# Output-projection bias of three attention stages: from a GpSimd add on the residual to a one-row TensorE matmul, with GpSimd's wait for the weights taken out

## What was changed

The bias is no longer loaded to 128 partitions but as one row, `bor`. `out` follows its matmul with a second one, of one contraction row: the constant row of ones times `bor`, accumulated into the same PSUM. GpSimd's add and its semaphore are gone, and VectorE waits for the load of the residual itself. GpSimd no longer waits for the weights at the start of a stage; this line stood in all four attention stages, that without a bias too.

```diff
-        bob = sb("bob", [P, D])
+        bor = sb("bor", [1, D])
...
             if bo is not None:
-                load_w(bob[:], bo.rearrange("(a d) -> a d", a=1).to_broadcast([P, D]))
+                load_w(bor[:], bo.rearrange("(a d) -> a d", a=1))
...
-                pe.matmul(bankM[:, 0:D], oT[:], w[:, 3, :], start=True, stop=True).then_inc(s_y.sem, 1)
+                ins = pe.matmul(bankM[:, 0:D], oT[:], w[:, 3, :], start=True, stop=(bo is None))
+                if bo is not None:
+                    ins = pe.matmul(bankM[:, 0:D], ones_row[:], bor[:], start=False, stop=True)
+                ins.then_inc(s_y.sem, 1)
...
-            def add_residual(v, ch, b, lm, loaded, biased):
+            def add_residual(v, ch, b, lm, loaded):
                 v.wait_ge(s_y.sem, s_y.at(b + 1))
-                if lm % GB == 0 and bo is None:
+                if lm % GB == 0:
                     v.wait_ge(s_xr[lm // GB].sem, loaded)
-                if lm % GB == 0 and bo is not None:
-                    v.wait_ge(s_xb.sem, s_xb.at(biased))
...
         @block.gpsimd
         def _(pool):
-            pool.wait_ge(s_w.sem, 16 * NW)
-            pool.sem_inc(s_step, 1)
             ins = pool.memset(vB[:], 0.0)
...
-                if c == 1 and lb % GB == 0 and bo is not None and live(1):
-                    t, l = (i, 0) if lb else (i - 1, 1)
-                    pool.wait_ge(s_xr[l].sem, (t + 1) * 16)
-                    pool.sem_inc(s_step, 1)
-                    pool.tensor_tensor(xr[:, l], xr[:, l], bob[:].unsqueeze(1).to_broadcast([P, GB, D]), ALU.add).then_inc(s_xb.sem, 1)
```

More of the change, by code:

```diff
@@ L178, in attention @@
         s_y = sem("y"); s_r = sem("residual"); s_v = sem("var"); s_pw = sem("pow"); s_xo = sem("x_done") if normed else s_r
-        s_xb = sem("residual_biased"); s_store = sem("stored"); s_bq = sem("q_bias_scaled"); s_dve = nc.alloc_semaphore(f"{tag}_dve_done")
+        s_store = sem("stored"); s_bq = sem("q_bias_scaled"); s_dve = nc.alloc_semaphore(f"{tag}_dve_done")
         s_pool = nc.alloc_semaphore(f"{tag}_pool_chain")
@@ L759, in step @@
                 if c == 3 and live(4):
-                    t, lm = i + (lb - 4) // 8, (lb - 4) % 8
-                    add_residual(v, ch, b - 4, lm, (t + 1) * 16, 2 * t + lm // GB + 1)
+                    add_residual(v, ch, b - 4, (lb - 4) % 8, (i + (lb - 4) // 8 + 1) * 16)
             def prologue(v, ch):
```

## The computation

```python
def _L1_xattn_ref(v, k, q, wq_w, wq_b, wk_w, wk_b, wv_w, wv_b, wo_w, wo_b):
    ...
    out = jnp.einsum('bhqk,bhkd->bhqd', attn, vh)
    out = out.transpose(0, 2, 1, 3).reshape(B, S, D_MODEL)
    return out @ wo_w + wo_b
# _L0_xattn_ref: ... return out @ wo_k + wo_b
# _L0_ffn_ref:   ... x = x + (o @ wo + bo), then the experts
# _L1_attn_ref:  ... return out @ Wo.T, no bias
x = _layernorm(x + stage(x))
```

## The kernel as it stood

| what | value |
|---|---|
| time, median of 3 runs | 5574.14 us (5571.02 to 5577.15) |
| profiled execution: its own time, its span | 5577.15 us, 5575.1 us |
| DVE busy | 4512.3 us (81%) |
| PE busy | 4029.1 us (72%) |
| POOL busy | 3140.3 us (56%) |
| ACT busy | 2779.2 us (50%) |
| bias add on POOL, L874, `x_` | x32, 44.8 us, mean 1398 ns |
| bias add on POOL, L874, `f_` | x16, 20.3 us, mean 1267 ns |

### Profiler output for the unedited kernel

How to read it: one execution, slowest core, us unless ns; L and a number is a source line. 1 busy time by engine, 2 the same in 40 slices (tenths; PEclk the granted TensorE clock), 3 DMA queues, 4 the chain that set the end, 5 groups by cost and what they waited for, 6 DMA issues and landing times. The chain is left out here.

```text
span 5575.1 us, 103824 instructions
## 1 busy us (share of the span) xinstructions
PE 4029.1 (72%) x29177; PEld 2314.7 (42%) x29180; DVE 4512.3 (81%) x8773; ACT 2779.2 (50%) x6405; POOL 3140.3 (56%) x3422
## 2 busy tenths in 40 slices
PE   5777778777777787774777748887283888689943
PEld 2333233332333333332455536666283666456621
DVE  5999999999999999996898877776246777667778
ACT  3545555455555554552677734445374455345434
POOL 6877777777777777775565643324544222233302
PEclk8999989988998999987888869997696888799965
DMA  2111111011101110111545526666115555366511
GB/s 82 65 52 48 67 67 67 36 65 67 66 33 67 67 67 36 65 65 28 100 87 86 94 55 107 112 110 166 48 60 118 96 101 95 67 114 119 104 40 30
DMA packets 320172, 420.38 MB, mean 75 GB/s; under 512 B 40000, under 2 KB 301712, under 8 KB 309136
## 3 DMA queue, kind: packets, MB, share of 16 engines
q1 hardware_dynamic: 315536, 408.35, 31.4%
q0 software_dynamic: 4352, 8.95, 0.5%
HBM read 307.65 MB, written 109.58 MB: 75 GB/s over the span
## 5 line engine op out<-in xcount | busy, mean ns | idle before, releaser
L2184 POOL TENSOR_TENSOR m_h<-m_dtu,m_Bb 128x512 f32<-128x512 f32 x1024 | 1589.5, 1582 | 229.3 <-PE bank L1819 223.1
L1819 PE MATMUL bank<-m_h,ident 128*128 128x512 f32 x2048 | 1211.3, 682 | 500.1 <-DVE m_h L2083 487.2
L1819 PEld LDWEIGHTS bank<-m_h,ident 128*128 128x128 f32 x2048 | 362.0, 206 | 1163.3 <-DVE m_h L2083 1014.9
L2077 DVE TENSOR_TENSOR_SCAN m_h<-m_dA,m_h 128x512 f32<-128x512 f32 x512 | 750.5, 1466 | 6.3 <-DVE m_sz L2010 6.3
L2083 DVE TENSOR_TENSOR m_h<-m_h,bank 128x512 f32<-128x512 f32 x1024 | 674.2, 659 | 5.2 <-issue 3.4
L2077 DVE TENSOR_TENSOR_SCAN m_h<-bank,m_h 128x512 f32<-128x512 f32 x512 | 621.3, 1214 | 27.9 <-DVE m_sz L2010 11.9
L1966 ACT ACTIVATE bank<-m_dt,m_A 128x512 f32<-128x512 f32 x512 | 352.3, 688 | 495.6 <-DVE m_h L2077 435.5
L1966 ACT ACTIVATE m_dA<-m_dt,m_A 128x512 f32<-128x512 f32 x512 | 367.2, 717 | 429.4 <-DVE m_h L2077 425.6
L516 ACT ACTIVATE x_sm<-x_sm,x_nm 128x77 f32<-128x77 f32 x1024 | 353.5, 349 | 113.3 <-DVE x_nm L679 112.9
L861 POOL TENSOR_TENSOR x_sm<-x_sm,x_gp 128x308 f32<-128x308 f32 x256 | 219.5, 860 | 132.3 <-ACT x_sm L516 132.3
L377 PE MATMUL bank<-ident,x_sm 128*77 128x128 f32 x1024 | 195.9, 322 | 134.5 <-DVE x_pT L702 121.5
(11 more groups left out here) (422 smaller groups left out, 10560.0 us busy)
## 6 DMA issues: line engine op xcount, KB each, us to landing
m_Bb<-m_B SPq DMA_DIRECT2D x32, 4096.0 KB, 12.0
x_Ks<-x_k_parts SPq DMA_DIRECT2D x32, 462.0 KB
x_q_parts<-x_qp SPq DMA_DIRECT2D x32, 384.0 KB, 4.0
x_Qs<-x_q_parts SPq DMA_DIRECT2D x32, 384.0 KB
f_Ks<-f_k_parts SPq DMA_DIRECT2D x16, 768.0 KB
a_Ks<-a_k_parts SPq DMA_DIRECT2D x16, 768.0 KB
x_xp<-x_stage SPq DMA_DIRECT2D x32, 256.0 KB
x_Qs<-x_q_parts SPq DMA_DIRECT2D x32, 256.0 KB
```

The costliest lines, as they stand in the source:

```text
L1819: pe.matmul(banks[4 + c], ident[:], h[:, k % RING, :], start=(s == 0), stop=(s == NS - 1)).then_inc(s_ya.sem, 1)
L2077: v.tensor_tensor_scan(h[:, k % RING, :], decays[k % AHEAD], h[:, k % RING, :], 0.0, ALU.mult, ALU.add).then_inc(s_h.sem, 1)
L2184: pool.tensor_tensor(h[:, k % RING, :], dtu[:, d, c, :], Bb[:, d, s, :], ALU.mult).then_inc(s_dB.sem, 1)
```

## Timing with the edit

Run time went up by 1.2%.

The changed kernel takes 5638.97 us (median of 4 runs, 5631.46 to 5650.88) against 5575.65 us for the kernel before on the same chip: ratio 1.0116, 95% interval 1.0097 to 1.0136. It is slower by 63 us. The profiled executions span 5630.9 us and 5575.1 us, 55.8 us apart, and this is where those lie. A "start" runs from VectorE's first memset of a stage to TensorE's first scores, a "loop" from there to the last residual or norm operation on VectorE; all are differences of start times in the two traces.

The account below looks back on a forecast made before the run. It took x0 as bound by VectorE and TensorE as busy 85 and 89% in f0 and x1. Sum: 5574 - 18 (starts) + 23 (loops) - 6 (GpSimd's adds), about 5573 us; likeliest 5570, range 5553 to 5586.

Parts of the forecast that it names:

- the cost put on the loops: Steady loops of x0, f0 and x1: TensorE's 192 added float32 matmuls add 23 us, as 3, 10 and 10.
- The starts: Stage starts: without GpSimd's wait for weights, 6 us saved each in x0, f0, x1, almost nothing in a1; 18 us.
- The size of one bias matmul: TensorE, behind the projection: two more passes add about 0.22 us, 14 us in each of three stages.
- x0 bound by VectorE: Loop of attention stage x0: VectorE bounds it, so TensorE's added matmuls cost only 3 us.
- x1: Loop of attention stage x1: TensorE is busy 89% of the stretch, so the added matmuls cost 10 us.
- f0: Loop of attention stage f0: TensorE busy 85%, its transposition of maxima waits for the later residual add; 10 us added.
- GpSimd's adds: 48 adds of about 1.3 us on GpSimd: removing them gives back some 6 us, most in x0.
- a1: Attention stage without output bias: almost nothing saved at its start, no cost put on its loop.

## Looking back

### Why the prediction was wrong

The forecast was no change or a little faster, 5570 us in a range of 5553 to 5586. Measured were 5639 against 5576 before. The main cause is the bias matmuls that TensorE got: the same kernel without them takes 5558.8 us, 80 us less. In the profiled executions about 47 us of this lie in the three loops that run them (x0 23.7, f0 4.4, x1 18.7), 22 us in the loop of `a1`, which runs none, and 9 us in the experts. The 22 us, and some 12 us that x1 got back, come from where the added instructions put the code behind them. Against all that stand 21 us gained at the starts of the stages. The step that failed is the cost put on the loops: 23 us for the three that run the bias matmul, and nothing for the stages behind it.

- **The starts, right.** The prediction said that the first cast of q is held back by GpSimd's memset, that the memset only waits for weights it doesn't need, and that 18 us would be saved in x0, f0 and x1 and nothing in a1. The cast fell from 7.83 to 1.15 us, the three starts became 7.1, 7.5 and 7.3 us shorter, a1's 1.1 us longer, and the old kernel with the wait alone removed was 21 us faster (5556.8 us, ratio 0.9969, 0.9955 to 0.9983). One premise had no support in the row cited for it: VectorE's memset of Ks had ended before GpSimd's began. It was true all the same; beside GpSimd's memset it took 4.17 us as before.
- **The size of one bias matmul, wrong.** It was put at 0.22 us, as two more passes in the shadow of the projection's. The traces show 0.32 us from the projection to the next matmul before and 0.84 after, so 0.5 us, more than twice the price. The step took the duration of one instruction group for its price in a stream: each float32 pass brings a weight load of its own, 182 ns with one contraction row as against 189 with 128, and the passes of the two matmuls follow each other 0.21 us apart. That the price goes by the passes is borne out by the bias matmul in bfloat16, one pass and one load: it adds 0.26 us.
- **x0 bound by VectorE, wrong.** VectorE was busy 90% of that loop, and the extra work on TensorE was charged 3 us. It cost 23.7 (605.2 us without the bias matmul, 628.9 with it), or 20 to 38 by all the kernels: 605 to 609 us in six without the bias matmul, 628.9 and 642.8 in two executions with the same float32 code. The two engines wait for each other within a sequence: VectorE's wait for scores went from 40.2 to 62.6 us. A busy share of 90% left the other engine on the path all the same. The clock goes with it: in four kernels without the bias matmul the mean granted clock in the loop of x0, in slices of 10 us, was 0.84 to 0.85, in three with it 0.80 to 0.82. Between the two levels of 1.2 and 2.4 GHz that is the lower one for 30 to 32% of the time and for 35 to 39%. The two executions with the same code had 0.82 and 0.80, so 14 us more came with a lower clock, at the same work. A bias matmul of one pass in bfloat16 took only 0.26 us a sequence in TensorE's order, and x0 still took 630.4 us, in the slowest of ten executions. Which of queueing and clock costs how much was not told apart, and why the clock falls stays open.
- **x1, wrong.** It was charged 10 us. 64 bias matmuls of 0.5 us are 32 us of TensorE's time. The difference to the kernel without bias matmuls is only 18.7 us (435.6 to 454.3), but the two have x1's code in different places. With x1's code starting at the same place the cost is nearly whole: moved by 192 instructions, as the bias matmuls ahead move it, the loop takes 424.1 us without and 454.3 with them, 30.2 us more; moved by 0 or 256 it takes 435.6 to 436.5 us without and 460.2 with them, about 24 us more.
- **f0, right in size.** It was charged 10 us. The loop took 515.6 and 517.3 us with the float32 bias matmul and 503.2 to 509.4 in three kernels without it that fetched as many instruction packets, 18: 6 to 14 us. (Against the kernel without any bias it is 4.4, but that one fetched 27 packets there.) TensorE had waited 34.7 us in this loop for the normalized output and had room.
- **GpSimd's adds, over-valued.** 6 us were to come back. x0's loop took 605.2 us without them and 607.2 to 609.0 with them, and the totals without the wait, with the adds (5556.8 us) and without add and bias (5558.8), don't differ. The second of these had nine more instruction packets in f0, so a gain of some 5 us there would not have shown.
- **a1, not foreseen at all.** The prediction took the effect of an edit to end with the stages that it edits. The added instructions moved TensorE's code in a1, whose loop then had instruction packets fetched while it ran: 36 in the stage for 19, and 44 us of waits without a releaser for 13. Its loop went from 564.3 to 583.1 us. That the place is the cause is shown from both sides: 192 instructions that only increment a semaphore nobody reads, put into the old kernel where TensorE is idle, make a1 591.4 us with 46 packets and the kernel 5588.3 us; 256 of them leave a1 at 560.1 us with 19 packets and the kernel at 5573.7 us. And 64 of them in the changed kernel (192 + 64 = 256) bring a1 back to 564.7 us.

  Packets are 16 KB (1.49 MB in 91). One turn of a1's loop has about 1,650 TensorE instructions in the built program (the trace has 1,504 matmuls and weight loads a turn). The Trainium skill, "Runtime: NRT & Kernel Launch", section "Instruction fetch mechanics", says that TensorE's instruction memory has 128 KiB and is refilled in blocks of 16 KiB, 256 instructions, and that a taken branch to a block outside the current window of two stalls on a fetch. The packet size agrees with the trace; the window of two does not, as before the change TensorE ran this loop, 6.4 blocks long by that size, for 310 us without one packet. A loop body of 6.4 blocks touches one block more or less by where it begins, and might fit or not by that; this is an inference, and no run here shows how many blocks are held.

  Nor is the place all there is: of the six kernels without the bias matmul, which have the same TensorE code up to the end of f0, three fetched a burst of nine packets in f0's loop and took 510 to 512 us for it, and three did not and took 503 to 509.
- **The experts**, +9.0 us, are open. 6.9 of these are in one stretch, GpSimd's scatter of rows (64 issues in 86.7 us for 79.8). In six of the seven other kernels profiled the experts took 396 to 397 us, one of them the changed kernel plus 64 idle instructions; in the seventh, 11.5 us more, TensorE's first matmul there came 17 us late, behind 192 increments put in front of it.

The loop of x1 without the bias matmul takes 424 us in the two kernels with TensorE's code moved by 192 instructions and 436 in the others, with the same number of packets. The traces show where 9 of the 12 us lie: stalls of TensorE without a seen releaser, 12.8 us in place of 21.7, in the first and last turns. Why the same packets stall it less there stays open.

### What to carry to other kernels

A bias through a matmul with one contraction row costs TensorE as much as a full one of as many columns and passes, here 0.5 us in float32; put it there only where TensorE waits, and leave the add on an engine with time to spare. Price an added matmul by the distance from one start to the next in a busy stretch, not by its duration, and look at which engine the busiest one waits for before calling its partner free. When an edit adds or removes instructions, look also at the loops behind it: if a loop body is several instruction packets long, compare the packets of the instruction queue and the waits named "issue" (no releaser seen) before blaming the edit itself, and try a shift by idle instructions. And when two versions are compared stage by stage, compare them with the code at the same place: x1's loss looked like 18.7 us and was 24 to 30. Memsets that need no data should not stand behind a wait for weights, above all if another engine's casts are held back while they run.

### What the runs showed of the hardware that was not expected

- 192 idle TensorE instructions ahead of a loop of 1,650 made this loop 31 us and the kernel 14.6 us slower than 256 did (5588.3 against 5573.7 us), by fetches of nine packets in every second turn or so, with stalls of 2 to 6 us. The kernel with 256 lost 7 us in f0, by a burst of nine packets ahead of any changed TensorE code.
- The next loop behind, x1, was 12 us shorter with its code moved by 192 (424.1 against 435.6 us), with the same packets and fewer stalls.
- The Qs memset on GpSimd (13.75 us) held back VectorE's cast from float32 to bfloat16, 7.83 us, where a cast of the same shape with nothing beside it takes 0.43, but not VectorE's own memsets beside it (4.17 and 3.47 us with or without).
- One more small matmul for each sequence in x0 went with a mean granted clock of 0.80 to 0.82 instead of 0.84 to 0.85 over a loop of 600 us.
